# Expert weights in DRAM by partition instead of by row, from the third expert on

### What is the reference?

```python
def _L0_ffn_ref(x, router_w, gate_w, up_w, down_w, shared_gate_w, shared_up_w, shared_down_w):
    ...
    scores = jax.nn.softmax(xf @ router_w, axis=-1)
    topk_scores, topk_idx = jax.lax.top_k(scores, TOP_K)
    combine = jnp.zeros((N, E), dtype=x.dtype).at[jnp.arange(N)[:, None], topk_idx].add(topk_scores)
    g = jnp.einsum('nh,ehf->enf', xf, gate_w)
    u = jnp.einsum('nh,ehf->enf', xf, up_w)
    y = jnp.einsum('enf,efh->enh', jax.nn.silu(g) * u, down_w)
    routed = jnp.einsum('enh,ne->nh', y, combine)
    shared = jax.nn.silu(xf @ shared_gate_w) * (xf @ shared_up_w) @ shared_down_w
    return (shared + routed).reshape(B, S, H)

x = x + ga * _L0_attn_ref(h, ...)      # a recurrence over the tokens, 1024 x 1024 state
h = _layernorm(x, axis=-1) * (1 + cb) + sb
x = x + gb * _L0_ffn_ref(h, ...)       # 8 experts of 1024 x 1024 x 3, two per token, and a shared one
```

### What was edited?

The experts from the third on (units 3 to 8) have their weights in new DRAM tensors, in which the eight 1024-element rows that go to one partition stand next to each other: 32 KB for each of 128 partitions. Each load of such a matrix is then described as 128 pieces of 8192 elements instead of 1024 pieces of 1024 elements. The new order is made when the inputs are laid out, ahead of the launch. The first two experts, the shared expert and all other weights keep their rows. What lands on the chip is the same, at the same places, and nothing of the order of the work is changed. On a path that is taken only when an expert overflows its slots, the same function is called.

```diff
+ROWS = 2
...
-    d_gw = nc.dram_tensor("gw", [NE, D, D], F32, kind="ExternalInput")
...
+    d_gw = nc.dram_tensor("gw", [ROWS, D, D], F32, kind="ExternalInput")
+    d_gwp = nc.dram_tensor("gwp", [NE - ROWS, P, DT * D], F32, kind="ExternalInput")
...
+                    elif u <= ROWS:
+                        t, row, first = (d_gw, d_uw, d_dw)[which], D, (u - 1) * D * D
                     else:
-                        t, row, first = (d_gw, d_uw, d_dw)[which], D, (u - 1) * D * D
+
+                        g.dma_start(ap(dst, 0, [[DT * D, P], [1, DT * D]]),
+                                    ap((d_gwp, d_uwp, d_dwp)[which], (u - 1 - ROWS) * D * D, [[DT * D, P], [1, DT * D]])
+                                    ).then_inc(done, 16)
+                        return
                     g.dma_start(ap(dst, 0, [[DT * D, P], [D, DT], [1, D]]),
                                 ap(t, first, [[row, P], [P * row, DT], [1, D]])).then_inc(done, 16)
...
+    def by_partition(a):
+
+        t = np.asarray(a, dtype=np.float32)[ROWS:].reshape(NE - ROWS, DT, P, D)
+        return np.ascontiguousarray(t.transpose(0, 2, 1, 3)).reshape(NE - ROWS, P, DT * D)
```

More of the change, by code:

```diff
@@ L290, in build_program @@
     d_rw = nc.dram_tensor("rw", [D, NE], F32, kind="ExternalInput")
-    d_gw = nc.dram_tensor("gw", [NE, D, D], F32, kind="ExternalInput")
-    d_uw = nc.dram_tensor("uw", [NE, D, D], F32, kind="ExternalInput")
-    d_dw = nc.dram_tensor("dw", [NE, D, D], F32, kind="ExternalInput")
+    d_gw = nc.dram_tensor("gw", [ROWS, D, D], F32, kind="ExternalInput")
+    d_gwp = nc.dram_tensor("gwp", [NE - ROWS, P, DT * D], F32, kind="ExternalInput")
+    d_uw = nc.dram_tensor("uw", [ROWS, D, D], F32, kind="ExternalInput")
+    d_uwp = nc.dram_tensor("uwp", [NE - ROWS, P, DT * D], F32, kind="ExternalInput")
+    d_dw = nc.dram_tensor("dw", [ROWS, D, D], F32, kind="ExternalInput")
+    d_dwp = nc.dram_tensor("dwp", [NE - ROWS, P, DT * D], F32, kind="ExternalInput")
     d_sgw = nc.dram_tensor("sgw", [D, 2 * D], F32, kind="ExternalInput")
@@ L1908, in make_inputs @@
         "rw": f32(L0_ffn_router_w),
-        "gw": f32(L0_ffn_gate_w), "uw": f32(L0_ffn_up_w), "dw": f32(L0_ffn_down_w),
+        "gw": f32(L0_ffn_gate_w)[:ROWS], "uw": f32(L0_ffn_up_w)[:ROWS], "dw": f32(L0_ffn_down_w)[:ROWS],
+        "gwp": by_partition(L0_ffn_gate_w), "uwp": by_partition(L0_ffn_up_w), "dwp": by_partition(L0_ffn_down_w),
         "sgw": f32(L0_ffn_shared_gate_w), "suw": f32(L0_ffn_shared_up_w),
```

### What did one profiled run look like?

The page is one execution under the profiler, slowest core; times in us unless marked ns, Lnnn a source line. Parts: engine busy times, 40 slices in busy tenths (PEclk is TensorE's granted clock), DMA queues, the critical chain, the costliest instruction groups (busy, mean ns, idle before and its releaser), DMA issues.

```text
span 1583.2 us, 22747 instructions; the slowest of 8 cores (1542.5 to 1583.2 us)
## 1 busy us (share of the span) xinstructions
PE 1407.4 (89%) x7825; PEld 700.6 (44%) x7825; DVE 734.0 (46%) x1278; ACT 493.7 (31%) x784; POOL 300.9 (19%) x209
## 2 busy tenths in 40 slices
PE   0488889898999898999998899999989799999897
PEld 0343444444454454544543444644434344444353
DVE  2526565757463655656546524532222222223676
ACT  1145444444455444435434321122112111111010
POOL 0038876813400001001001110000000000001130
PEclk9999999999999999999998999999999999999998
DMA  9964356525774522122174477489999999976663
GB/s 237 254 129 134 107 149 132 173 67 113 205 148 120 110 74 85 63 85 81 45 169 148 106 203 169 130 202 191 205 209 200 218 167 204 194 141 228 225 213 133
DMA packets 82373, 244.16 MB, mean 154 GB/s; under 512 B 7365, under 2 KB 7493, under 8 KB 77638
## 3 DMA queue, kind: packets, MB, share of 16 engines
q0 software_dynamic: 47440, 112.75, 36.1%
q1 hardware_dynamic: 26870, 92.05, 17.6%
q10 hardware_dynamic: 7936, 37.75, 9.6%
HBM read 262.46 MB, written 78.64 MB: 215 GB/s over the span
## 4 chain that ended last, share of the span: by engine, by line
PE 67%; DMA 16%; DVE 9%; issue 5%; POOL 1%; ACT 1%; SPq 0%; DVEq 0%; POOLq 0%; ACTq 0%
PE prep L668 9%; PE u L932 7%; DMA w0u<-uw 6%; PE u L830 5%; PE gate L901 5%; PE up L901 4%; PE up L898 4%; PE gate L898 4%; PE up L733 4%; PE up L760 3%; PE prep L932 3%; PE gate L733 3%; DMA ygb<-yx,sl 3%; DMA w1u<-suw 3%; DMA wmb<-wmod 3%
## 5 line engine op out<-in xcount | busy, mean ns | idle before, releaser
L1420 DVE TENSOR_TENSOR act<-up,sgb 128x512 bf16<-128x512 f32 (+1 forms) x128 | 84.1, 658 | 312.6 <-PE up L901 194.0
L1088 ACT ACTIVATE sgb<-gate 128x512 bf16<-128x512 f32 (+1 forms) x128 | 73.0, 570 | 460.3 <-PE gate L901 226.4
L1296 DVE TENSOR_TENSOR WT<-WT,u 128x512 f32<-128x512 f32 x240 | 153.2, 680 | 43.4 <-PE u L830 43.1
L830 PE MATMUL u<-Gsb,Ktk 128*128 128x512 bf16 x480 | 125.8, 385 | 29.8 <-DVE WT L1296 28.7
L668 PE MATMUL prep<-hft,s_thK 128*128 128x512 bf16 x512 | 122.1, 386 | 7.8 <-ACT hft L997 3.4
L1058 ACT CAST Wbf<-WT 128x1024 bf16<-128x1024 f32 x120 | 124.7, 1041 | 6.8 <-DVE WT L1296 6.7
L1607 POOL DMA_INDIRECT hx<-h2m,sl x28 | 29.1, 1039 | 430.5 <-DVE sl L1403 424.8
L1549 POOL TENSOR_SCALAR x2b<-x2b,silc 128x1024 f32<-128x1024 f32 x28 | 79.9, 2852 | 19.9 <-DMA x2b<-wmod 19.0
L830 PEld LDWEIGHTS u<-Gsb,Ktk 128*128 128x128 bf16 x480 | 43.2, 98 | 86.1 <-issue 49.3
L668 PEld LDWEIGHTS prep<-hft,s_thK 128*128 128x128 bf16 x512 | 50.0, 99 | 70.7 <-issue 16.2
L1029 ACT ACTIVATE Kft<-prep,kb 128x512 bf16<-128x512 f32 x64 | 44.0, 687 | 113.6 <-PE prep L668 113.6
(11 more groups left out here) (250 smaller groups left out, 2303.9 us busy)
## 6 DMA issues: line engine op xcount, KB each, us to landing
hx<-zero ACTq DMA_DIRECT2D x4, 5120.0 KB, 31.3
x2b<-wmod POOLq DMA_DIRECT2D x32, 512.0 KB, 5.4
yx<-ring SPq DMA_DIRECT2D x32, 512.0 KB, 6.8
xb<-x SPq DMA_DIRECT2D x19, 512.0 KB
wmb<-wmod SPq DMA_DIRECT2D x8, 1024.0 KB, 13.6
x2b<-x SPq DMA_DIRECT2D x16, 512.0 KB, 4.5
hx<-zero ACTq DMA_DIRECT2D x4, 2048.0 KB, 11.9
pair<-gw POOLq DMA_DIRECT2D x4, 2048.0 KB, 30.1
```

The costliest lines, as they stand in the source:

```text
L830: m = t.matmul(U[jh][:, 0:512], Ktk[s % 2][:, cc * D + dt * P:cc * D + (dt + 1) * P], Gsb[:, cc * D + jh * 512:cc * D + (jh + 1) * 512], s ...
L1296: v.tensor_add(w, w, U[jh][:, 0:512]).then_inc(S["v_W"], 1)
L1420: v.tensor_mul(act[k % 2][:, fj * ACW:fj * ACW + COLS[k]], R[2 + n % 2][:, 0:COLS[k]], sgb[n % 2][:, 0:COLS[k]]).then_inc(v_act, 1)
```

### How long did it take before?

| what | value |
|---|---|
| time before, median of 3 runs | 1592.87 us (1587.56 to 1785.51) |
| time of the profiled execution | 1584.75 us |
| its span on core 7, the slowest | 1583.2 us |
| spans of the odd cores 1, 3, 5, 7 (role 1) | 1576.9, 1571.1, 1576.0, 1583.2 us |
| spans of the even cores 0, 2, 4, 6 (role 0) | 1558.6, 1542.5, 1545.1, 1556.4 us |
| TensorE busy on core 7 | 1407.4 us (89%) |
| chain of waits on core 7 | PE 67%, DMA 16%, DVE 9%, issue 5% |
| GpSimd's queue (q0), whole span | 47440 packets, 112.75 MB, 36.1% of 16 engines |
| DMA share on core 7, 1119 to 1168 us and 1215 to 1265 us | 1.05 and 1.07 |
| issue to landing, medians | gate (w0g, pair) 28.9 and 30.1 us, up (w0u, w1u) 43.6 and 42.9, down (w0d, w1d) 19.8 and 18.6 |

### What happened to the run time?

Faster: a run takes 1.0% less time than it did.

The kernel with the change takes 1574.12 us (median of 4 runs, 1570.8 to 1724.4) against 1590.7 us of the kernel before in the same rounds (1587.56 to 1785.51). The ratio is 0.9896, with a 95% interval of 0.986 to 0.9932: 16.6 us faster, with 11 to 22 us inside the interval. The highest time of each kernel comes from a disturbed execution, in which the cores of one die got a lower clock; such executions are left out of every ratio and mean here.

A forecast was written before the change was run, and what follows sets the result against it. Weight loads on the DMA engines were taken to bound the odd cores. Waits of 17 us plus some 2.7 us of low-clock matmuls after each long one gave at most 22 us; 14 expected, so 1579 us, range 1562 to 1600.

The forecast's parts named there:

- 20 ns: Casting queue's weight loads: guessed cost of one piece, part of the gap between 209 ns and 158 ns per packet.
- some 4 us: An expert's three weight loads, 40 us on the casting queue before, would take some 4 us less.
- at the pace of their weight loads: Experts on odd cores: DMA share above 1, an up load of 49.53 us in the chain, TensorE idling 15.4 + 1.7 us.
- the clock came back in part: TensorE after each of two long waits: low-clock matmuls, 3.57 instead of 1.73 us, some 2.7 us to regain.
- The sum of the forecast: Odd cores: 17 us of weight waits plus low-clock matmuls after the two long ones, at most 22 us on the path.
- At most 22 us: Upper bound on the odd cores' path: weight waits and low-clock matmuls that faster loads could remove.
- the 14 us expected: Gain expected of the at most 22 us, as stores and other loads on those engines still stretch some of it.
- about 44 us an expert: TensorE on odd cores: time needed for an expert without the 9.0 us wait, against 48.7 us with waits.
- a second bound: Even cores, 640 slots per expert, bound by TensorE, end at up to 1558.6 us: no more than 24 us to gain.
- 8 us for stores and other loads: Part of the 22 us on the odd cores' path not expected as gain, since stores and other loads stretch it.
- long pieces hold an engine while small transfers wait: Danger on the DMA engines: output stores and expert rows come late; with loads 12% longer, about 1623 us.

### Why was the prediction right?

The forecast was 1579 us, 14 us faster, with 1562 to 1600 us as the range; 1574.12 us was measured, 16.6 us faster than the kernel before (ratio 0.9896, 0.986 to 0.9932). The main cause is the number of pieces in which GpSimd's queue moves the expert weights: 128 of 32 KB for each matrix instead of 1024 of 4 KB. With the new layout kept and the loads cut into 4 KB pieces again, the gain was gone (ratio 1.0016, 0.998 to 1.0052). With 2 KB pieces the kernel took 1609.24 us, ratio 1.010 (1.0069 to 1.0131). The stage spoken of below runs from GpSimd's issue of unit 3's gate load to that of unit 9's; units 3 to 8 are the six experts whose weights the change moves.

**The price of a piece.** The prediction read the casting queue at 209 ns for a packet of 4 KB and guessed 20 ns of that to be the cost of a piece. Taking the queue's engine time between 1120 and 1265 us over what it wrote, mean of the four odd cores, a matrix of 2.097 MB costs:

| pieces of one matrix | engine time of one load | over 16 engines | stage, mean of odd cores | span of the odd cores, mean: profiled execution / all counted | kernel |
|---|---|---|---|---|---|
| 2048 of 2 KB | 240 us | 15.0 us | 295.6 us | 1598.4 / 1602.7 us (7) | 1609.24 us |
| 1024 of 4 KB, new layout | 219 us | 13.7 us | 287.5 us | 1588.3 / 1587.0 us (9) | 1595.53 us |
| 1024 of 4 KB, rows (before) | 214 us | 13.4 us | 277.4 us | 1576.8 / 1585.4 us (20) | 1592.71 us |
| 256 of 16 KB | 200 us | 12.5 us | 269.7 us | 1566.4 / 1570.4 us (8) | 1578.57 us |
| 128 of 32 KB (the change) | 194 us | 12.1 us | 270.6 us | 1566.8 / 1566.2 us (3) | 1574.12 us |

From before to after that is (214 - 194) / 896 = 22 ns a piece, and from 4 to 2 KB (240 - 219) / 1024 = 21 ns: about one tenth of a 4 KB packet. Within the new layout, from 4 to 32 KB, it is (219 - 194) / 896 = 28 ns. These are engine times under load, and they scatter: between 930 and 1065 us, where all five kernels make the same loads of 4 KB, the same mean lies at 204 to 212 us, so one step of about 20 us gives the price only roughly. What carries it is that every step between 2 and 32 KB goes the same way and, up to 16 KB, the kernels' times go with it. What a piece spends its time on, no run shows. An expert's three loads went from 40.1 to 36.4 us, 3.7 us less, where "some 4 us" was forecast (20 ns for each of 2688 pieces over 16 engines is 3.4 us). The 20 ns was a guess, and that it came so near is luck.

The Trainium skill ("DMA: Bandwidth & Descriptors", "Why small descriptors are slow") also has a fixed cost for each packet, but of about three cycles, and finds packing small descriptors together worth it only up to 256 bytes. The measurement decides: here 4 KB pieces of a casting load still paid about 10%.

A smaller part may come from GpSimd. Its issue of a load took 0.88 us with 1024 pieces and 0.55 us with 128, and on core 7 the issues of a down and a gate load stand in the chain right ahead of each of the two up loads that TensorE waited for longest. That is 0.7 us an up load at most, and it shrinks and grows with the number of pieces as the engine time does, so no run separates the two.

**What of it lies on the path.** The odd cores were said to run at the pace of their weight loads. They did: TensorE's 17.1 us of waits for expert weights on core 7 fell to 4.7 us. Two of the waits of before were long, and in the eight matmuls behind each the granted clock was 0.50, the 1.2 GHz level. In TensorE's timeline of core 7, where eight such matmuls at full clock take 1.89 us (last: the wait before):

```profile
1168.19 3.57 PE L901 MATMUL gate<-hfe,w0g 128*128 128x512 bf16 x8 [6.39 <-DMA w0u<-uw]
1265.63 3.57 PE L901 MATMUL gate<-hfe,w0g 128*128 128x512 bf16 x8 [8.99 <-DMA w0u<-uw]
```

The waits for weights that are left after the change:

```profile
1159.48 1.89 PE L905 MATMUL gate<-hfe,w0g 128*128 128x512 bf16 x8 [1.98 <-DMA w0u<-uwp]
1205.61 3.04 PE L905 MATMUL gate<-hfe,pair 128*128 128x512 bf16 x8 [2.74 <-DMA w1u<-uwp]
```

The granted clock was 1.00 in the first of these groups (2.4 GHz) and 0.59 in the second. So the clock came back in part, as forecast. The sum of the forecast closes on core 7: before, the waits of 17.1 us and the first sixteen matmuls behind the two long ones, which took 1.8 and 2.6 us longer than such matmuls at full clock, make 21.5 us; the stage was 22.3 us longer than the 259.0 us that it takes when no load is late.

The stage took 281.4 us before and 271.3 us after on core 7, and 9 us less on cores 3 and 5. That is less than 16.6 us, most likely because the execution profiled before was a quick one, 1584.75 us against a median of 1592.71 in 22 runs: its odd cores took 1576.8 us on average, those of the 20 counted runs 1585.4 us. Two executions near their medians, one with 4 KB and one with 32 KB pieces in the same layout, differ by 287.5 - 270.6 = 16.9 us in this stage. Over all counted runs the odd cores took 19.2 us less with the change, and the even cores 3.5 us less (1548.2 against 1551.7 us).

**The bound.** At most 22 us were said to be on the path, read from that quick execution. With seven eighths of the down loads of units 3 to 8 left out, no load was late in the stage on cores 3, 5 and 7, which took 259.0 us, and the kernel took 1571.62 us (ratio 0.9848). The stage of before is 15.6 to 22.3 us above that floor on the four odd cores in the profiled execution. In an ordinary one, whose odd cores take 8.6 us longer, there may be more: without those weights the odd cores took 1559.8 us on average (1553.9 to 1567.6 in four executions), 25.6 us less than before. So the bound was perhaps some microseconds too low for the times that were compared, and the 14 us expected within it was a share that nothing worked out. That it came within 3 us of the measured 16.6 is in part luck. TensorE's share was forecast as about 44 us an expert; 259.0 / 6 = 43.2 us. The even cores set a second bound: in the 20 counted runs of before their slowest ended between 1544.3 and 1568.3 us, the slowest odd core always later.

**What was given back.** The prediction left 8 us for stores and other loads that stretch the stage, without working them out, and named as its danger that long pieces hold an engine while small transfers wait. This happened, in small. The largest landing time of an expert's rows on each odd core went from 19.1 to 21.8 us (before) to 38.2 to 49.1 us (32 KB), with 28.7 to 33.0 us for 16 KB, 17.8 to 21.5 us for 4 KB in the new layout and 17.9 to 20.5 us for 2 KB; the share of the engines that the queue of these rows took from 1120 to 1350 us was 5.1 to 6.1%, against 5.9 to 6.0% before. A packet of the casting queue took 1321 to 1387 ns with 32 KB and 202 to 209 ns with 4 KB before. The Trainium skill ("DMA: Bandwidth & Descriptors", "Queues, rings and completion order") says that a DMA engine takes turns between queues packet by packet. By that rule each turn of the casting queue holds up the other queues for one such packet, some 6.5 times as long as before, and the traces agree in direction: the longest landing times doubled. TensorE waited for it 0.3 to 2.8 us on three odd cores and 9.1 us on core 1 of the profiled execution, which thereby ended at 1574.3 us, 2.6 us below before. In the one execution profiled with 16 KB pieces, the fastest of its ten, these waits were gone and the waits for weights were longer by about as much, and the kernel's time was the same within its interval (0.9907, 0.9879 to 0.9935). Why each odd core has one load of rows that takes 38 to 49 us, when their median is 14 to 20 us, stays open.

### What carries over to other kernels?

When the DMA engines are full, count the pieces of a load and not only its bytes: divide a queue's engine time by its megabytes at two piece sizes, and multiply the price of a piece by the pieces that the path sees. Find the floor by leaving out part of the loads: what the stage takes then bounds all that a better layout can bring. Read a bound from an execution near the median, not from a quick one. Before you choose the longest piece, look at what the small transfers on other queues of the same engines do; here half the length took their waits off TensorE in the execution profiled, and the kernel's time could not be told apart from that with the full length.

### What was not expected of the hardware?

- A piece still had a price well above 4 KB: 21 ns from 2 to 4 KB, and (219 - 200) / 768 = 25 ns from 4 to 16 KB in the same layout. Between 16 and 32 KB the difference, 6 us of engine time for 128 pieces, is too small to give a price.
- GpSimd's issue of a load got shorter with fewer pieces: 1.15 us for 2048, 0.88 for 1024, 0.71 for 256 and 0.55 for 128. This is about (1.15 - 0.55) / 1920 = 0.3 ns a piece.
- A cast load's bytes close together in DRAM, 32 KB for each partition with short gaps, were moved no faster than eight rows of 4 KB that lie apart, as long as the pieces had the same length (219 against 214 us of engine time, kernel ratio 1.0016, 0.998 to 1.0052).
